# Layer 1's router for all four batches in one strip-wise product

**Trace summary.** How to read it: one execution, slowest core, us unless ns; L and a number is a source line. 1 busy time by engine, 2 the same in 40 slices (tenths; PEclk the granted TensorE clock), 3 DMA queues, 4 the chain that set the end, 5 groups by cost and what they waited for, 6 DMA issues and landing times. The chain is left out here.

```text
span 355.1 us, 4496 instructions; the slowest of 8 cores (350.7 to 355.1 us)
## 1 busy us (share of the span) xinstructions
PE 312.7 (88%) x1550; PEld 186.0 (52%) x1550; DVE 247.9 (70%) x582; ACT 169.0 (48%) x321; POOL 102.5 (29%) x111
## 2 busy tenths in 40 slices
PE   8499999999979667679899899959799989979995
PEld 8247577685755465516333344644255855644344
DVE  2244977969999783787798666723977439967573
ACT  3136355754820832116697767028455037861212
POOL 3433053350503348000400000023376120069500
PEclk9789999999999955867999899989989999989999
DMA  7999799600101479410000000031000000000000
GB/s 114 298 308 283 168 279 250 199 2 0 45 2 45 165 202 237 108 31 1 2 2 1 2 2 2 0 114 63 2 0 0 2 0 2 2 0 0 2 0 30
DMA packets 18550, 26.30 MB, mean 74 GB/s; under 512 B 3840, under 2 KB 14544, under 8 KB 18384
## 3 DMA queue, kind: packets, MB, share of 16 engines
q1 hardware_dynamic: 18528, 26.03, 26.7%
HBM read 20.86 MB, written 5.11 MB: 73 GB/s over the span
## 5 line engine op out<-in xcount | busy, mean ns | idle before, releaser
L1306 ACT ACTIVATE l_PT<-banks 128x512 f32<-128x512 f32 (+1 forms) x44 | 33.5, 790 | 17.1 <-PE banks L1493 17.0
L469 PE MATMUL banks<-w_qkv,l_xnT 128*128 128x512 f32 x64 | 31.1, 632 | 3.5 <-DMA w_proj<-in_w_proj 3.5
L1357 DVE TENSOR_REDUCE l_nmax<-banks 128x1 f32<-128x512 f32 x48 | 30.3, 682 | 5.4 <-PE banks L1481 5.4
L1493 PE MATMUL banks<-l_KQ 99*128 99x512 bf16 x64 | 22.0, 403 | 1.6 <-ACT l_PT L1306 1.0
L2421 POOL TENSOR_TENSOR l_scaled<-l_X,l_source 128x512 f32<-128x512 f32 x14 | 15.9, 1160 | 21.7 <-DVE l_source L2562 21.2
L469 PEld LDWEIGHTS banks<-w_qkv,l_xnT 128*128 128x128 f32 x64 | 12.3, 203 | 16.6 <-issue 12.8
L1481 PE MATMUL banks<-l_KQ 96*128 96x512 bf16 x48 | 17.7, 411 | 2.2 <-DVE l_nmax L1357 1.8
L309 ACT ACTIVATE l_k_tok<-banks 128x256 f32<-128x256 f32 x16 | 6.2, 384 | 27.3 <-PE banks L469 27.3
L1504 PE MATMUL banks<-l_PT,l_V 128*32 128x512 f32 x128 | 17.9, 633 | 0.0
L1696 POOL CAST l_tern_wb<-l_raw 128x1536 bf16<-128x1536 f32 x4 | 5.8, 1462 | 35.9 <-DVE l_tern_out L1739 32.9
L975 DVE TENSOR_REDUCE l_nmax<-banks 128x2 f32<-128x1024 f32 x8 | 9.7, 1221 | 8.7 <-PE banks L1061 8.7
(11 more groups left out here) (360 smaller groups left out, 793.1 us busy)
## 6 DMA issues: line engine op xcount, KB each, us to landing
l_KQ<-l_split SPq DMA_DIRECT2D x8, 384.0 KB, 10.0
w_qkv<-in_w_qkv SPq DMA_DIRECT2D x2, 768.0 KB, 7.5
x<-in_x SPq DMA_DIRECT2D x3, 512.0 KB, 11.1
w_ternary<-l_tern_out SPq DMA_DIRECT2D x4, 384.0 KB, 2.3
l_split<-l_PT SPq DMA_DIRECT2D x4, 384.0 KB, 3.7
l_split<-l_PT SPq DMA_DIRECT2D x6, 256.0 KB, 4.7
l_w_raw<-in_w_up SPq DMA_DIRECT2D x2, 704.0 KB, 12.1
w_inner<-in_w_in SPq DMA_DIRECT2D x1, 1344.0 KB, 9.9
```

Source lines behind the costliest of these rows:

```text
L469: last = nc.tensor.matmul(ps[kv_bank(b, t)][:, :], xnT[:, c, t * P:(t + 1) * P], w.qkv[:, c, C:3 * C], start=(c == 0), stop=(c == CT - 1))
L1306: nc.scalar.activation(PT[:, first:first + size, :], source, ACT.Exp, scale=SCALE).then_inc(p_ready, 1)
L1357: nc.vector.tensor_reduce(nmax[:, H % 2, tile:tile + 1], ring_bank(TILE, n)[:, :], axis=AX.X, op=ALU.max, negate=True).then_inc(smax_read, 1)
L1493: last = nc.tensor.matmul(ps[KEY_BANK + bank + m][:, :], KQ[whole, KEY, g, j, kt * P:(kt + 1) * P], KQ[whole, QUERY, g, j, :], start=True, ...
```

**Starting point.**

| what | before |
|---|---|
| time, median of the runs | 357.76 us |
| profiled execution: own time / span of its slowest core | 356.91 / 355.1 us |
| spans of the eight cores | 350.7 to 355.1 us |
| PE busy (share of the span) | 312.7 us (88%) |
| PEld busy | 186.0 us (52%) |
| DVE busy | 247.9 us (70%) |
| ACT busy | 169.0 us (48%) |
| POOL busy | 102.5 us (29%) |
| 113 to 140 us: PE busy, granted clock | 18.99 us, 0.68 |
| 140 to 165 us: PE busy, granted clock | 19.75 us, 0.73 |
| 165 to 225 us, three stretches of 20 us: granted clock | 1.00, 0.91, 1.00 |

**Task.**

```python
def _L1_ffn_ref(x, router_w, router_b, expert_w, expert_b):
    ...
    xf = x.reshape(bs, h)                      # bs = tokens of all batches, h = 256
    logits = xf @ router_w + router_b          # 16 experts
    S = jax.nn.softmax(logits, axis=-1)
    G, idx = jax.lax.top_k(S.T, k)             # k = bs / 16
    ...
    y = jnp.zeros((bs, h), dtype=x.dtype).at[idx.reshape(-1)].add(weighted.reshape(-1, h))
...
xn = _layernorm(x, axis=-1)
x = x + _L1_attn_ref(xn, ...) + _L1_ffn_ref(xn, L1_ffn_router_w, L1_ffn_router_b, L1_ffn_expert_w, L1_ffn_expert_b)
```

**Patch.** The router's 16 columns are padded to a strip of 32. They become the stationary operand, in four column strips of the array, one for each block, and the turned inputs of the four blocks stream, 512 columns each, into one PSUM bank. ScalarE copies that bank, TensorE turns it back in four transposes, one softmax handles all four blocks, and four transposes of 128 columns turn all gates. One store sends the gates out, with the padding. The order on TensorE, ScalarE and VectorE changes with it: all router work stands between the score pairs. The search's rounds stand at slots 2, 5, ... 29 and 32, 34, ... 40 in place of 0, 3, ... 27 and 30, 32, 35, 37, 40, and VectorE prepares the gates just ahead of the first round.

```diff
-    w.router = loaded("w1_router", "w1", [P, CT, EXPERTS], aps["w1_router"].rearrange("(c p) n -> p c n", p=P))
+    w.router = loaded("w1_router", "w1", [P, CT, STRIP], aps["w1_router"].rearrange("(c p) n -> p c n", p=P))
...
-        return xnT if b == OWN_BATCH else otherT[:, b % 2]
+        return xnT if b == OWN_BATCH else thirdT if b == B - 1 else otherT[:, b - 1]
...
-        sp.wait_ge(gt_ready, B)
-        sp.dma_start(early.gate_out, gateT[:, :, :].rearrange("e b s -> e (b s)")).then_inc(early.gate_stored, 16)
+        sp.wait_ge(gt_ready, 1)
+        sp.dma_start(early.gate_out.rearrange("e b s -> b e s"), gateT[:, :]).then_inc(early.gate_stored, 16)
-        sp.dma_start(early.gate[:, :], early.gate_out.rearrange("e (g s) -> (e g) s", s=SEGMENT)).then_inc(early.gate_loaded, 16)
+        sp.dma_start(early.gate[:, :], early.gate_out[0:EXPERTS].rearrange("e b (h s) -> (e b h) s", s=SEGMENT)).then_inc(early.gate_loaded, 16)
...
-        def exponentials(pair):
-            act.wait_ge(lmax_ready, pair + 1)
-            mine = logit[:, 2 * pair:2 * pair + 2, :, :]
+        def take_logits():
+            act.wait_ge(logits_made, 1)
+            nc.scalar.activation(logitT[:, :], ps[LOGITS][:, :], ACT.Identity).then_inc(logits_read, 1)
+
+        def exponentials():
+            act.wait_ge(lmax_ready, 1)
+            mine = logit[:, :, :, 0:EXPERTS]
...
         copy_turned(1)
         normalise(2)
         copy_turned(2)
-        exponentials(0)
         normalise(3)
-        take_gates(0)
         copy_turned(3)
-        take_gates(1)
-        exponentials(1)
-        take_gates(2)
-        take_gates(3)
+        take_logits()
+        exponentials()
+        take_gates()
         early.take_experts = take_experts
 
     @block.vector
...
-        def centre_logits(pair):
-            mine = logit[:, 2 * pair:2 * pair + 2, :, :].rearrange("p b t e -> p (b t) e")
-            lmaxes = lmax[:, :, :].rearrange("p b t -> p (b t)")
-            dve.wait_ge(logits_made, 2 * pair + 2)
-            n = 2 * TT
-            own.link(nc.vector.tensor_tensor(mine, ps[LOGITS][:, pair * n * EXPERTS:(pair + 1) * n * EXPERTS].rearrange(
-                "p (t e) -> p t e", t=n), w.router_b[:, :].unsqueeze(1).broadcast_to([P, n, EXPERTS]), ALU.add))
-            own.link(nc.vector.tensor_reduce(lmaxes, mine, axis=AX.X, op=ALU.max))
-            nc.vector.tensor_tensor(mine, mine, lmaxes.unsqueeze(2).broadcast_to([P, n, EXPERTS]),
-                                    ALU.subtract).then_inc(lmax_ready, 1)
-
-        def gates(pair):
-            mine = logit[:, 2 * pair:2 * pair + 2, :, :].rearrange("p b t e -> p (b t) e")
-            lsums = lsum[:, :, :].rearrange("p b t -> p (b t)")
-            dve.wait_ge(gexp_ready, pair + 1)
+        def centre_logits():
+            mine = logit[:, :, :, 0:EXPERTS]
+            turned_back = ps[LOGITS].rearrange("p (t b e) -> p t b e", b=B, e=STRIP)[:, :, :, 0:EXPERTS]
+            flat = lambda ap: ap.rearrange("p t b e -> p (t b) e")
+            over = lambda ap: ap.rearrange("p t b -> p (t b)").unsqueeze(2).broadcast_to([P, TT * B, EXPERTS])
+            dve.wait_ge(logits_turned, 1)
+            own.link(nc.vector.tensor_tensor(flat(mine), flat(turned_back), w.router_b[:, :].unsqueeze(1).broadcast_to(
+                [P, TT * B, EXPERTS]), ALU.add))
+            own.link(nc.vector.tensor_reduce(lmax[:, :, :].rearrange("p t b -> p (t b)"), flat(mine), axis=AX.X, op=ALU.max))
+            nc.vector.tensor_tensor(flat(mine), flat(mine), over(lmax[:, :, :]), ALU.subtract).then_inc(lmax_ready, 1)
+
+        def gates():
+            mine = logit[:, :, :, 0:EXPERTS].rearrange("p t b e -> p (t b) e")
+            lsums = lsum[:, :, :].rearrange("p t b -> p (t b)")
+            dve.wait_ge(gexp_ready, 1)
-            nc.vector.tensor_tensor(mine, mine, lsums.unsqueeze(2).broadcast_to([P, 2 * TT, EXPERTS]),
+            nc.vector.tensor_tensor(mine, mine, lsums.unsqueeze(2).broadcast_to([P, TT * B, EXPERTS]),
...
         for half in range(2):
             take_values(half)
         statistics(3)
-        centre_logits(0)
         copy_turned(2)
-        gates(0)
         shifts(3)
-        for i in range(3):
+        for i in range(2):
             first_maxima(i)
         copy_turned(3)
+        first_maxima(2)
         first_maxima(3)
+        centre_logits()
         first_maxima(4)
-        centre_logits(1)
-        first_maxima(5)
-        gates(1)
-        for i in range(6, PAIRS):
+        gates()
+        for i in range(5, PAIRS):
             first_maxima(i)
 
     @block.tensor
...
+                pe.wait_ge(xt_first, b)
+                pe.wait_ge(xt_second, b)
...
-        def logit_tile(b, t):
-
-            if t == 0:
-                pe.wait_ge(xt_first, b + 1)
-                pe.wait_ge(xt_second, b + 1)
-                if b == 2:
-                    pe.wait_ge(lmax_ready, 1)
-            place = (b * TT + t) * EXPERTS
-            last = product(ps[LOGITS][:, place:place + EXPERTS], lambda c: turned(b)[:, c, t * P:(t + 1) * P],
-                           lambda c: w.router[:, c, :])
-            if t == TT - 1:
-                last.then_inc(logits_made, 1)
-
-        def turn_gates(b):
-            pe.wait_ge(gate_ready, b // 2 + 1)
-            if b:
-                pe.wait_ge(gt_ready, b)
-            else:
-                pe.wait_ge(q1_ready, 1)
+        def route():
+            pe.wait_ge(xt_first, B)
+            pe.wait_ge(xt_second, B)
+            pe.wait_ge(krot_done, 2)
+            for c in range(CT):
+                for b in range(B):
+                    last = nc.tensor.matmul(ps[LOGITS][b * STRIP:(b + 1) * STRIP, :], w.router[:, c, :], turned(b)[:, c, :],
+                                            start=(c == 0), stop=(c == CT - 1), tile_position=(0, b * STRIP))
+            last.then_inc(logits_made, 1)
+
+        def turn_logits():
+            pe.wait_ge(logits_read, 1)
-                last = nc.tensor.transpose(ps[GATES][0:EXPERTS, t * P:(t + 1) * P], logit[:, b, t, :], k.ident[:, :])
+                last = nc.tensor.transpose(ps[LOGITS][:, t * P:(t + 1) * P], logitT[:, t * P:(t + 1) * P], k.ident[:, :])
+            last.then_inc(logits_turned, 1)
+
+        def turn_gates():
+            pe.wait_ge(pads_set, 1)
+            pe.wait_ge(gate_ready, 1)
+            pe.wait_ge(q1_ready, 1)
+            for t in range(TT):
+                last = nc.tensor.transpose(ps[GATES][:, t * P:(t + 1) * P],
+                                           logit[:, t, :, :].rearrange("p b e -> p (b e)"), k.ident[:, :])
...
         up(QR, HI, 1).then_inc(qr_made, 1)
         pe.wait_ge(k.last.x_done, 2 * B - 1)
         up(K1, LO, 0).then_inc(k1_made, 1)
-        logit_tile(0, 0)
         pe.wait_ge(krot_done, 1)
         up(QRS, HI, 2).then_inc(qr_made, 1)
-        logit_tile(0, 1)
         pe.wait_ge(k.last.x_done, 2 * B)
         up(Q1, HI, 0).then_inc(q1_made, 1)
-        logit_tile(0, 2)
-        logit_tile(0, 3)
         turn_input(1)
         pe.wait_ge(krot_done, 2)
         pe.wait_ge(k1_ready, 1)
...
             if t % 2:
                 last.then_inc(v_made, 1)
         pe.wait_ge(qrot_done, 2)
-        for t in range(TT):
-            logit_tile(1, t)
         turn_input(2)
-        for t in range(TT):
-            logit_tile(2, t)
         first_scores(0)
         first_scores(1)
-        turn_gates(0)
+        turn_input(3)
         first_scores(2)
-        turn_input(3)
+        route()
         first_scores(3)
-        turn_gates(1)
-        logit_tile(3, 0)
-        logit_tile(3, 1)
+        turn_logits()
         first_scores(4)
-        logit_tile(3, 2)
-        logit_tile(3, 3)
         first_scores(5)
-        turn_gates(2)
+        turn_gates()
         first_scores(6)
-        turn_gates(3)
         first_scores(7)
-        pe.wait_ge(gt_ready, B)
+        pe.wait_ge(gt_ready, 1)
         early.expert_tile = expert_tile
 
 
...
-ROUND_SLOTS = [3 * n if n < EARLY_ROUNDS else 30 + 5 * (n - EARLY_ROUNDS) // 2 for n in range(ROUNDS)]
+ROUND_SLOTS = [2 + 3 * n if n < EARLY_ROUNDS else 32 + 2 * (n - EARLY_ROUNDS) for n in range(ROUNDS)]
...
         next_trial(0)
         for i in range(AHEAD):
             maximum(1, i)
-        double_gates()
         for G in range(HEAD_GROUPS):
             for slot in range(STEP_UNITS):
+                if (G, slot) == ROUND_AT[0]:
+                    double_gates()
                 if (G, slot) in ROUND_AT:
                     count(ROUND_AT.index((G, slot)))
                 if unit := query_unit(G, slot):
```

More of the change, by code:

```diff
@@ L555 @@
 L1_HEADS, L1_LAT, EXPERTS = 16, 64, 16
+STRIP = P // B
 ROT = 8
@@ L608, in layout1 @@
     a["w1_router_b"] = f["L1_ffn_router_b"]
-    a["w1_router"] = f["L1_ffn_router_w"]
+    a["w1_router"] = np.pad(f["L1_ffn_router_w"], ((0, 0), (0, STRIP - EXPERTS)))
     a["w1_expert"] = f["L1_ffn_expert_w"]
@@ L641, in __init__ @@
         self.gate = sb("gate", [P, SEGMENT])
```

(26 more changed lines are left out.)

**After the run.** Change in run time: +2.8%.

The changed kernel is slower: 368.34 us median of 11 runs against 359.1 us median of 10 runs of the kernel before beside it; ratio 1.0279, 95% interval 1.023 to 1.0328. Of 357.76 us that ratio is 10.0 us.

What follows compares the result with a forecast made beforehand. From about 126 to 155 us it took two chains as the bound, keys and queries through HBM, then TensorE-VectorE score pairs, not TensorE's work; 357.76 + 0.5 + 1.0 - 0.7 = 358.6 us, range 356.0 to 361.0.

Steps and rivals of the forecast that it cites:

- no change beyond 2%: Whole kernel: chance 0.94 of a time within 2%, 0.03 faster and 0.03 slower by more.
- whatever their spacing in slots: Search: the last five rounds take 12.0 us, 2.4 us each, however many slots lie between them.
- the later start: Search: the last five rounds begin two slots later, estimated to add 1.0 us.
- The rival: Without router products TensorE idles before 138 us; clock low through scores and router, falling again in search: 366 us, chance 0.03.
- No gain ahead of the first score product: Before 138 us: the score product waits for split keys and queries through HBM, a chain left untouched; no gain.
- 0.5 us more forecast: Score pairs, handed between TensorE and VectorE with the new router work in series: the eighth pair ends 0.5 us later.
- the 2.1 to 3.9 forecast: New router product among the score pairs: 16 records in strips, 2.1 to 3.9 us depending on the clock.
- stored about when they were: End of the router, beside the score pairs: gates are stored at about the same time as before.
- The 0.7 us to come back: Start of the attention: search rounds that leave it give back 0.7 us.

**Why the prediction was wrong.**

The forecast was 358.6 us, 356.0 to 361.0, and no change beyond 2%. The kernel came out 2.8% slower (ratio 1.0279, 1.023 to 1.0328).

**The main cause is the new slots of the search's rounds; the strip router alone costs nothing that shows.** With the rounds put back at their former slots, and the strip router kept, the kernel took 1.0011 times the time before (0.9968 to 1.0054). With the new slots alone in the former kernel it took 1.0144 times (1.0063 to 1.0226), about half of the loss. The loss lies in one stretch on TensorE. It begins where the score maxima of group 3, the last group of heads, are turned to go out through DMA, and ends at the tie product behind the last round. It grew from 16.4 to 23.1 us with the new slots alone, and to 23.85 us in the changed kernel (medians of eight cores).

**The step that failed: "whatever their spacing in slots".** The forecast took the five late rounds as 12.0 us, fixed by their own chain on VectorE and TensorE, and priced the later start at 1.0 us. The rounds took 18.0 us on the slowest core. Three things were missed.

- *The late start and the closer spacing cost about 4 us at the full clock.* The bound of the last early round came 2.35 us behind the turn of group 3's maxima, where it came 0.17 us behind it before. And the first late round's counts now stand on TensorE behind the first product of group 3, which waits for those maxima: with TensorE's waits filled by products that nobody reads that round took 4.4 us, not 2.4. In sum the stretch took 20.46 us against 16.4 where the clock held; 0.2 to 0.7 us of that is due to these products, which let group 3 start 6.0 us behind its maxima in place of 5.35 to 5.87. With the late rounds two and a half slots apart the stretch took 18.2 us on the one core where the clock held, 1.8 us more than before, for which the forecast had 1.0. Most of the rest goes with the closer spacing: with only the first wait filled, on the one core where the clock held, TensorE stood 1.18 and 0.70 us at the counts of two late rounds, and the score products that follow them in the program came behind.
- *The wait for the maxima.* The new slots put two counts of the last early round on ScalarE ahead of the copy of group 3's maxima, so their first transfer is issued 1.96 us behind the turn in place of 0.55 to 0.84. TensorE, which did not wait there before, waits 0.6 us with the new slots alone, 0.45 to 1.09 us with the strip router alone and 1.07 to 1.59 us with both. In every kernel with the strip router a packet of 16 KB on a queue named "instruction" runs among the three transfers of these maxima on all eight cores, and they take 3.3 to 4.0 us; in the two kernels with the former router it does not, and they take 2.9 us. That the packet delays them is read from the traces and was not tried apart.
- *The clock.* The forecast asked what the rounds wait for, and not what TensorE would be left with. The last slots have no scores for a next group. With no round between slot 29 and slot 32, and then one in every second slot, they leave TensorE waiting for the maxima and then up to 1.18 us for counts. Its granted clock fell from 1.00 to 0.50, from 2.4 to 1.2 GHz, on all eight cores: on two at the wait for the maxima, on six behind that for the counts. That costs another 3 to 3.5 us on the six (23.4 to 24.0 us in the stretch against 20.46) and 6.6 us on the two (27.1), and the slowest core sets the time. With the new slots alone no core fell at the first wait.

Filling all these waits kept the clock at 1.00 on all four cores that could be read. Filling only the first still let it fall on five of six, behind the second; spacing the rounds wider, with the first wait left in, still let it fall on five of six, at the first. So it is shown by intervention that the unfilled waits bring the clock down; idle time and too little work are not told apart by it. In median spans of single cores the filling gives back about 4.6 of some 9.5 us (356.9 us, with 361.5 in the changed kernel and 352.0 before); the time of a whole kernel with the waits filled was not measured cleanly. What of the second half of the loss is the longer wait, and what the router's later group 0 (below), was not taken apart.

The Trainium skill, "TensorE: Matmul & The Clock Gate", section "HAM oscillation — how this bites in real kernels", tells of a kernel with thin tiles whose wait for DMA puts the array back to the half clock. The trace of the slowest core agrees in kind: it waited for the maxima, and eight records of strip products took 1.94 us behind that in place of 1.07. But that kernel's waits are given as about 3 to 5 us, and here one of 1.51 us, with 0.58 us some 3 us ahead of it, went with the fall.

**The rival was named, with the wrong reason and the wrong chance.** The forecast's slower case was a clock that falls "again in the search", 366 us, at 0.03; that is close to what came. It blamed the missing router products. They are not it: with the former router in place the clock fell in the search too, and with the strip router and the former rounds it did not.

**What held.** No gain ahead of the first score product: it came at 137.87 us behind an 8.00 us wait, where it had come at 138.36 behind 1.96. The scores: from the first product to the end of the last maximum 16.4 us before (138.36 to 154.75) and 16.5 after (137.87 to 154.32), against 0.5 us more forecast. The strip product took 2.6 us, within the 2.1 to 3.9 forecast.

**Smaller misses.** Gates "stored about when they were": the store was issued 1.2 us earlier behind the first score product, but took 6.0 us in place of 2.6, and the maxima of group 0 stand behind it in the same queue, so group 0 starts 23.2 us behind that product in place of 21.6 (medians of eight cores). The 0.7 us to come back from taking rounds out of the start, for which the forecast gave no row, was not seen in the changed kernel (45.4 us from group 0 to the maxima of group 3, 45.1 before); with the new slots alone it was 44.6, within a spread of 5 us between cores. Why the router's later group 0 does not show in the time when the rounds are put back (its interval reaches to 0.5%, 1.9 us) was not tried apart.

**What to carry to other kernels.**

When a side chain is moved in a schedule, ask what the main engine does in the slots that it leaves and in those that it enters: here work that "only waits for itself" had also been spreading TensorE's load. Read the granted clock of the stretch, and list the waits of TensorE that come to stand close together, before a move is priced by the chain's own period. If a change has two parts on different paths, undo each alone; here the one with most of the diff was neutral by itself, and the two together cost twice what the other cost alone.

**What the runs showed of the hardware.**

- The clock fell behind quite short waits with light work around them: waits of 0.58 and 1.51 us some 3 us apart on the slowest core, and on six others behind one of 1.18 us some 5 us after the wait for the maxima. Neither was certain. Six cores of eight kept their clock through the first pair (1.07 to 1.59 us); with that wait filled one of six kept it behind the second, and with the rounds at their former slots none of eight fell behind a wait of 0.45 to 1.09 us.
- Once at 0.50 it stayed there long with PE shown as busy: on the slowest core from 212 to 230 us, at 5.46 to 6.00 us of busy time in 6.00. Part of that busy time is products of three columns, shown with 0.43 and 0.57 us a pair.
- The same ahead of the scores: from 126 to 138 us the former router's products of 16 columns and the turns beside them kept PE busy for 8.92 us at a granted clock of 0.50; without those products PE was busy for 2.08 us, at 0.50 as well. Leaving them out cost nothing there.
- A load of the score maxima (three of 4 KB each group) took 1.60 to 1.99 us from issue to landing in the 511 cases, over all cores of the seven profiles, in which no 16 KB packet of the "instruction" queue overlapped it, and 2.03 to 3.23 us in the 161 in which one did. Why the packet falls among the loads of group 3 in some kernels and not in others was not tried.
- The store of 256 KB from 128 partitions took 6.0 us from its issue to the next one, that of 128 KB from 16 partitions 2.6. Whether the padding or the shape does it was not tried. The Trainium skill, "DMA: Bandwidth & Descriptors", section "Anatomy of one DMA — SWDGE (gpsimd) path", puts the fixed part of a transfer on that path at about 2.0 us. These stores go out on SyncE's queue; the smaller one is near that figure, the larger one is not.
